# Real queries projected in four parts between the last encoder tiles, with their weights outside the ring

### Which function is being tuned?

```python
def enc(W1, b1, g, be, W2, b2):
    h = gelu(_ln(x @ W1.T + b1, g, be))            # x: (1024, 2048), W1, W2: (2048, 2048)
    return (h @ W2.T + b2).reshape(Bsz, 4, 512)
sr = enc(er_W1, er_b1, er_g1, er_be1, er_W2, er_b2)
si = enc(ei_W1, ei_b1, ei_g1, ei_be1, ei_W2, ei_b2)
qr = heads(sr @ Wq_r.T + bq_r)                     # the real states' queries
qi = heads(si @ Wq_i.T + bq_i)
kr = heads(sr @ Wk_r.T + bk_r)
...
```

### Which lines change?

The query weights (`q`, 0) leave the stream. They are loaded into 8 KB per partition where `x_hi` was, after EI1 is done, and split into halves that stand where `x_hi` and `x_lo` were; the load is issued between EI2 tiles 3 and 4 of the stream and waits for no ring buffer. The four query parts are made after EI2 tiles 4, 7, 10 and 13 (counted from one) instead of in one stretch after tile 6. The conversions on ScalarE and VectorE follow the new order. VectorE makes the selectors before the second weight tile instead of after the fifth, and the mask after three more tiles.

```diff
@@ -42,15 +42,16 @@
 
 
 ER1, EI1, ER2, EI2 = range(4)
-EI2_BEFORE_Q = 6
+
+FIRST_Q = 4
+EVERY_Q = 3
 BIAS_IN_ER1 = 12
 HALVES = 2
 HALF = D // HALVES
 HK = HALF // P
 INT = NT * HALVES
 STREAM = ([(m, k) for m in (ER1, EI1, ER2) for k in range(KT)]
-          + [(EI2, k) for k in range(EI2_BEFORE_Q)] + [("q", 0)] + [(EI2, k) for k in range(EI2_BEFORE_Q, KT)]
-          + [("k", 0), ("q", 1), ("k", 1), ("v", 0), ("v", 1), ("o", 0), ("o", 1)]
+          + [(EI2, k) for k in range(KT)] + [("k", 0), ("q", 1), ("k", 1), ("v", 0), ("v", 1), ("o", 0), ("o", 1)]
           + [("int", t) for t in range(INT)])
 SPLIT = len(STREAM)
 RING = 6
@@ -157,6 +158,9 @@
         m_hi = at_kb("m_hi", 113, [P, 2, DK, TOK], F32R)
         m_lo = at_kb("m_lo", 129, [P, 2, DK, TOK], F32R)
 
+        q0_raw = at_kb("q0_raw", 113, [P, WIDE])
+        q0_lo = at_kb("q0_lo", 113, [P, WIDE], F32R)
+        q0_hi = at_kb("q0_hi", 121, [P, WIDE], F32R)
         a_hi = at_kb("a_hi", 177, [P, 2, NT, DK, P], F32R)
         a_lo = at_kb("a_lo", 145, [P, 2, NT, DK, P], F32R)
         neg_hi = at_kb("neg_hi", 193, [P, NT, DK, P], F32R)
@@ -209,6 +213,7 @@
 
 
         raw_in = [sem(f"raw_in{i}") for i in range(RING + 1)]
+        q0_in, q0_hi_done, q0_lo_done = sem("q0_in"), sem("q0_hi_done"), sem("q0_lo_done")
         hi_done, lo_done, tile_used = sem("hi_done"), sem("lo_done"), sem("tile_used")
 
         first_in, first_hi, first_lo = [sem(f"first_in{j}") for j in range(3)], sem("first_hi"), sem("first_lo")
@@ -335,7 +340,12 @@
                 load_x(3)
                 load(4)
                 load(5)
-                for s in range(RING, SPLIT):
+                for s in range(RING, at(EI2, FIRST_Q)):
+                    load(s)
+
+                sp.wait_ge(*encoded(EI1))
+                sp.dma_start(q0_raw[:, :], io["w_stream"][SPLIT + len(HEAD_TILES)]).then_inc(q0_in, 16)
+                for s in range(at(EI2, FIRST_Q), SPLIT):
                     load(s)
                 for which, (t, _) in HEAD.items():
 
@@ -556,16 +566,22 @@
                 copy_states(0)
                 split(s0 + 2)
                 split_states(0)
-                split(*range(s0 + 3, at("q", 0) + 3))
+                split(s0 + 3)
+                act.wait_ge(q0_in, 16)
+                act.activation(q0_hi[:, :], q0_raw[:, :], ACT.Identity).then_inc(q0_hi_done, 1)
+                split(*range(s0 + 4, s0 + FIRST_Q + EVERY_Q))
                 for mt in range(DK):
                     keep_query(mt)
-                    split(at("q", 0) + 3 + mt)
-                split(*range(at("q", 0) + 7, at("k", 1) + 1))
+                    first = FIRST_Q + EVERY_Q * (mt + 1)
+                    split(*range(s0 + first, s0 + min(first + EVERY_Q, KT)))
+                split(at("k", 0))
 
                 copy_states(1)
+                split(at("q", 1))
                 act.wait_ge(neg_bias_set, 1)
                 keep_key(0, 0)
                 split_states(1)
+                split(at("k", 1))
                 keep_key(0, 2)
                 split(at("v", 0), at("v", 1))
                 keep_key(1, 0)
@@ -862,6 +878,10 @@
                     dve.wait_ge(*((first_hi, j + 1) if j < 3 else (hi_done, 1)))
                     dve.tensor_tensor(w_lo[:, 0, cols], raw[:, 0, cols], w_hi[:, 0, cols].bitcast(F32),
                                       ALU.subtract).then_inc(first_lo if j < 3 else lo_done, 1)
+                dve.wait_ge(ident_set, 2)
+
+                one = [ident[:, t * QUAD:t * QUAD + ROWS].unsqueeze(2).broadcast_to([P, ROWS, P]) for t in range(2)]
+                dve.tensor_tensor(sel[:, :, :], one[0], one[1], ALU.add).then_inc(sel_set, 1)
                 split(1)
                 for i in range(1, 4):
                     split_x(i)
@@ -869,13 +889,10 @@
                 dve.wait_ge(b_hi_done, 1)
                 dve.tensor_tensor(rows[QUAD:QUAD + ROWS, :], b_raw[0:ROWS, :], rows[0:ROWS, :].bitcast(F32),
                                   ALU.subtract).then_inc(b_lo_done, 1)
-                dve.wait_ge(ident_set, 2)
-
-                one = [ident[:, t * QUAD:t * QUAD + ROWS].unsqueeze(2).broadcast_to([P, ROWS, P]) for t in range(2)]
-                dve.tensor_tensor(sel[:, :, :], one[0], one[1], ALU.add).then_inc(sel_set, 1)
+                split(*range(5, 8))
                 dve.tensor_reduce(mask[:, :], ident[:, :].rearrange("p (g b) -> p b g", b=QB), AX_X,
                                   ALU.add).then_inc(mask_set, 1)
-                split(*range(5, at(ER1, KT - 1) + 1))
+                split(*range(8, at(ER1, KT - 1) + 1))
                 for e in range(2):
                     s0 = at((ER1, EI1)[e], KT - 1) + 1
                     done = encoded((ER1, EI1)[e])
@@ -895,9 +912,13 @@
                 s0 = at(EI2, 0)
                 split(s0 + 2)
                 split_states(0)
-                split(*range(s0 + 3, at("k", 1) + 1))
+                split(s0 + 3)
+                dve.wait_ge(q0_hi_done, 1)
+                dve.tensor_tensor(q0_lo[:, :], q0_raw[:, :], q0_hi[:, :].bitcast(F32), ALU.subtract).then_inc(q0_lo_done, 1)
+                split(*range(s0 + 4, at("q", 1) + 1))
                 keep_key(1)
                 split_states(1)
+                split(at("k", 1))
                 keep_key(3)
                 split(at("v", 0), at("v", 1))
                 dve.wait_ge(mask_set, 1)
@@ -1122,11 +1143,15 @@
 
                 def project(name, e, mt, bank, done):
 
-                    s = at(name, e)
-                    tile_ready(s)
+                    if (name, e) == ("q", 0):
+                        pe.wait_ge(q0_lo_done, 1)
+                        wh, wl = q0_hi, q0_lo
+                    else:
+                        s = at(name, e)
+                        tile_ready(s)
+                        wh, wl = w_tile(s)
                     if mt == 0:
                         pe.wait_ge(s_lo_done, DK * (e + 1))
-                    wh, wl = w_tile(s)
                     for kt in range(DK):
                         cols = slice(kt * D + mt * P, kt * D + (mt + 1) * P)
                         last = by_features(ps[:, bank, :], s_hi[e][:, kt, :], s_lo[e][:, kt, :], wh[:, cols], wl[:, cols],
@@ -1298,10 +1323,11 @@
                 encode(ER2, range(5, KT))
                 encode(EI2, range(2))
                 turn_states(0)
-                encode(EI2, range(2, EI2_BEFORE_Q))
+                encode(EI2, range(2, FIRST_Q))
                 for mt in range(DK):
                     project("q", 0, mt, Q_BANK[0][mt], q_done)
-                encode(EI2, range(EI2_BEFORE_Q, KT))
+                    first = FIRST_Q + EVERY_Q * mt
+                    encode(EI2, range(first, first + EVERY_Q))
                 for mt in range(DK):
                     pe.wait_ge(q_free, mt + 1)
                     project("k", 0, mt, K_BANK[0][mt], k_done)
@@ -1422,7 +1448,7 @@
     tiles = {"q": ("Wq_r", "Wq_i"), "k": ("Wk_r", "Wk_i"), "v": ("Wv_r", "Wv_i"), "o": ("Wo_r", "Wo_i"),
              "meas": ("meas_Mr", "meas_Mi"), "post": ("post_W",)}
     stream = []
-    for name, i in STREAM + HEAD_TILES:
+    for name, i in STREAM + HEAD_TILES + [("q", 0)]:
         if name in encoder:
             stream.append(encoder[name][i * P:(i + 1) * P])
         elif name == "top_x":
```

### Where does the old version spend its time?

How to read it: one execution, slowest core, us unless ns; L and a number is a source line. 1 busy time by engine, 2 the same in 40 slices (tenths; PEclk the granted TensorE clock), 3 DMA queues, 4 the chain that set the end, 5 groups by cost and what they waited for, 6 DMA issues and landing times. The chain is left out here.

```text
span 416.4 us, 5180 instructions; the slowest of 8 cores (412.3 to 416.4 us)
## 1 busy us (share of the span) xinstructions
PE 398.2 (96%) x2163; PEld 335.3 (81%) x2163; DVE 299.9 (72%) x281; ACT 271.2 (65%) x291; POOL 11.1 (3%) x20
## 2 busy tenths in 40 slices
PE   2787999999999999999999899999999999999997
PEld 1555888888888888888888788788898899999987
DVE  3479767868959679649546788845979858899650
ACT  4466665899666997459665588767497685343323
POOL 4200000000000000000000000003000000000000
PEclk9998888888888888888899999999999999999999
DMA  8999999999999999999669983061325259892000
GB/s 214 327 349 338 338 343 328 310 308 298 305 338 323 317 292 316 319 331 273 198 183 310 343 275 102 2 173 54 90 93 175 90 166 288 292 275 79 2 2 0
DMA packets 14601, 95.33 MB, mean 229 GB/s; under 512 B 1752, under 2 KB 1753, under 8 KB 3442
## 3 DMA queue, kind: packets, MB, share of 16 engines
q1 hardware_dynamic: 14354, 94.90, 71.6%
q0 software_dynamic: 224, 0.10, 0.3%
HBM read 95.00 MB, written 0.00 MB: 228 GB/s over the span
## 5 line engine op out<-in xcount | busy, mean ns | idle before, releaser
L672 DVE TENSOR_TENSOR w_lo<-raw,w_hi 128x2048 fp32r<-128x2048 f32 x78 | 177.6, 2290 | 56.1 <-ACT w_hi L391 55.9
L391 ACT ACTIVATE w_hi<-raw 128x2048 fp32r<-128x2048 f32 x78 | 149.2, 1923 | 56.3 <-DMA raw<-w_stream 56.1
L1097 PE MATMUL ps<-w_hi,x_hi 128*128 128x512 f32 x124 | 38.1, 435 | 3.7 <-ACT w_hi L391 3.7
L1102 PE MATMUL ps<-w_lo,x_hi 128*128 128x512 f32 x124 | 37.3, 427 | 3.3 <-DVE w_lo L672 3.2
L1097 PE MATMUL ps<-w_hi,h_hi 128*128 128x512 f32 x128 | 37.7, 421 | 0.0
L1102 PE MATMUL ps<-w_lo,h_hi 128*128 128x512 f32 x128 | 37.6, 420 | 0.0
L1099 PE MATMUL ps<-w_hi,h_lo 128*128 128x512 f32 x128 | 37.5, 419 | 0.0
L1099 PE MATMUL ps<-w_hi,x_lo 128*128 128x512 f32 x124 | 37.5, 430 | 0.0
L1097 PEld LDWEIGHTS ps<-w_hi,x_hi 128*128 128x128 f32 x124 | 26.0, 214 | 10.7 <-ACT w_hi L391 4.5
L1102 PEld LDWEIGHTS ps<-w_lo,x_hi 128*128 128x128 f32 x124 | 25.9, 212 | 10.6 <-DVE w_lo L672 5.5
L1099 PEld LDWEIGHTS ps<-w_hi,x_lo 128*128 128x128 f32 x124 | 26.7, 215 | 5.6
(11 more groups left out here) (195 smaller groups left out, 619.4 us busy)
## 6 DMA issues: line engine op xcount, KB each, us to landing
raw<-w_stream SPq DMA_DIRECT2D x78, 1024.0 KB, 7.8
head_top_x<-w_stream SPq DMA_DIRECT2D x4, 1024.0 KB, 10.0
head_meas<-w_stream SPq DMA_DIRECT2D x2, 1024.0 KB, 10.3
x_raw<-xT SPq DMA_DIRECT2D x4, 256.0 KB, 13.3
raw<-w_stream SPq DMA_DIRECT2D x4, 256.0 KB, 6.2
extra_raw<-w_stream SPq DMA_DIRECT2D x1, 1024.0 KB, 5.7
head_x<-xT SPq DMA_DIRECT2D x1, 1024.0 KB, 7.8
head_post<-w_stream SPq DMA_DIRECT2D x1, 1024.0 KB, 9.8
```

What stands on the lines that cost most here:

```text
L391: act.activation(w_tile(s)[0], raw_tile(s), ACT.Identity).then_inc(hi_done, 1)
L672: dve.tensor_tensor(lo, raw_tile(s), hi.bitcast(F32), ALU.subtract).then_inc(lo_done, 1)
L1097: pe.matmul(ps[:, base + j, :], hi[:, k, :], wh[:, j * BANK:(j + 1) * BANK], start=False, stop=False)
L1102: last = pe.matmul(ps[:, base + j, :], hi[:, k, :], wl[:, j * BANK:(j + 1) * BANK], start=False, stop=k == KT - 1)
```

### How fast was the old version?

| | before |
|---|---|
| time, median of 3 | 418.91 us (418.55 to 419.5) |
| profiled execution: its time / span of the slowest core | 418.38 / 416.4 us |
| spans of the 8 cores | 412.3 to 416.4 us |
| TensorE matmul busy | 398.2 us, 96% |
| VectorE busy | 299.9 us, 72% |
| ScalarE busy | 271.2 us, 65% |
| mean granted TensorE clock | 0.923 |
| DMA | 95.33 MB, 229 GB/s over the span |

### Faster or slower?

New time over old: 0.9658, so faster.

| | before | changed |
|---|---|---|
| median of the executions that the first comparison counts | 418.87 us (10) | 404.52 us (3) |
| ratio there, 95% interval | | 0.9658 [0.9639, 0.9677] |
| granted TensorE clock by core, profiled execution | 0.919 to 0.927 on all eight | 0.996 to 1.000 on six, 0.925 and 0.929 on two |
| ratio beside each other later, all cores at 0.98 or more in both | | 0.9987 [0.9971, 1.0004] |

In seven of the ten executions of the changed kernel in that first comparison two to six cores had a lower clock (a mean of 0.86 to 0.93) and it took 424 to 432 us, which makes the plain median of ten 425.12 us; the ratio leaves these out. The profiled execution, 424.84 us, is like them: cores 6 and 7 went down to 0.81 at 189 us.

A forecast was written before the change was run, and what follows sets the result against it. TensorE was taken as the bound, never idle from 40 to 237 us, its work unchanged in amount. Sum: 418.9 - 2.0 - 1.1 + 4.6 + 0.9 = 421.3 us, range 415.8 to 423.0.

The forecast's parts named there:

- that the clock would stand at 0.81 until the transfers stop: Second encoder into the keys: transfers go on among the query parts, so 0.81 lasts about 6 us into the key phase.
- 5.5 us for a later end: Cost of the longer 0.81: 4.6 us more up to the keys and 0.9 us more in 6 us of keys.
- The silent DMA: Before the keys: the clock went to 1.00 only after the DMA fell silent at about 204 us.
- its 4.6 us: Between 207.4 and 238 us: 29.5 us of TensorE work takes 34.1 us at the lower clock.
- The 2.0 us for the wait and the slow matmuls behind it: Around 30 us: moving the selectors wins back 2.0 us of a 2.55 us wait and four half-clock matmuls, an estimate.
- The 1.10 us idle ahead of the keys: At 238 us: TensorE's 1.10 us of idleness behind the late key weights goes.
- The way to a faster kernel that the prediction named: Clock rises at the same place after all, released by query matmuls or lighter conversion: 415.8 us; chance of faster 0.27.

### Why was the prediction wrong?

The prediction said 421.3 us, slower; the kernel took 404.5 us against 418.9 us. **The main cause of the measured difference is TensorE's granted clock in the encoders: 0.81 from about 45 to 206 us on all eight cores of the kernel before, 1.00 in the executions of the changed kernel that are compared.** The keys begin at 225.4 us instead of 239.05 us, and what follows takes as long as before (177.2 us, 177.35 us). The order of the work itself gained nothing that can be measured: run beside each other with all cores of both near 1.00, the changed kernel took 0.9987 [0.9971, 1.0004] of the kernel before. Nor does the change keep the clock up for good: in seven of the first ten executions of the changed kernel two to six cores were down, and these took 424 to 432 us.

- **The step that failed: that the clock would stand at 0.81 until the transfers stop.** The prediction took the fall at about 45 us as given and asked only when it would end; it charged 5.5 us for a later end. In the changed kernel that early fall came on no core that was profiled, and in the executions that the ratio rests on no core was down at all. What the prediction said of the DMA is right: its share from 204 to 206 us went from 0.12 to 0.81, and TensorE no longer saw it silent; yet with the clock at 1.00 there was nothing that a silent DMA could have released.
- **The silent DMA didn't release the clock either.** In the kernel before, the clock rose within some 3 us of the end of the transfers, and the prediction read the one as the cause of the other. In the profiled execution of the changed kernel cores 6 and 7 went down at 189 us; their DMA was silent from 254 to 262 us, and the clock stayed at 0.81 with TensorE fully busy until about 349.6 us. On core 3 of the kernel before, the clock was up again at 205 us while the DMA still worked (a share of 0.45 in the microsecond before, 0.10 in the one behind). What the two kernels have in common is the length: 161 to 162 us at 0.81 on each of the eight cores before, 160 us on these two. So the order seen in the kernel before looks like a coincidence; what ends such a stretch wasn't tested. Nor did a full DMA mean 0.81 there: from 224 to 232 us its share was 1.00 and the clock 1.00. (The prediction began its 4.6 us at 207.4 us; the clock of core 5 rose at 207.75 us, which changes that term by less than 0.1 us.)
- **Why the early fall was gone** is shown only in part. On the two later chips falls went with the place of the selectors and not with the queries. On one, no core was down in six executions with the selectors moved alone, two were down in four of six with the queries changed alone, and in 8 of 16 of the kernel before; on the other, none in twelve of the changed kernel and 12 of 23 of the kernel before. Together, kernels with the 2.6 us wait behind the selectors had cores down in 24 of 45 executions, kernels with no such wait and no other stop put in its place in one of 26 (the one had 33 more matmuls in the first layer). But with the selectors at their old place and made twice, a wait of 5.1 us, cores were down in only one of ten, and in the first comparison they were down in seven of ten with no wait there at all. What brings the clock down isn't settled: 64 us of TensorE without gaps at 1.00 didn't in the execution that was profiled, and a stop of 3.3 us made by a late load didn't in three executions.
- **The 2.0 us for the wait and the slow matmuls behind it.** The wait did shrink from 2.55 to 0.20 us and the half-clock stretch behind it went, but at a clock of 1.00 this term is nothing. A tile comes every 3.08 us (1 MB at 340 GB/s) and takes 2.72 us of TensorE, so what TensorE loses early it catches up while tiles arrive: with the selectors made twice at their old place, so that TensorE waited 5.1 us, the kernel took 1.0012 [0.9996, 1.0029] of the kernel before, and with the selectors moved alone and no wait 1.0045 [1.0027, 1.0064]. What the term is worth at 0.81, where TensorE was never idle, no run shows.
- **The 1.10 us idle ahead of the keys.** It is gone, as said: the keys follow the last tile without a wait. But TensorE now waits 1.00 us at 182 us for the low half of the query weights, which come over the DMA between the tiles.
- **The way to a faster kernel that the prediction named**, 415.8 us, kept the fall too and only let the clock rise at the old place. A kernel that never goes down was in no branch, and the range ended 11 us above the result.

The level of 0.81 in the rows agrees with what the Trainium skill says in "TensorE: Matmul & The Clock Gate", under "Seeing it yourself": a peak-current limit takes TensorE to 13/16 of its clock (81.2%). It says that this takes the whole die; in the profiled execution of the changed kernel cores 6 and 7 were down (0.93 over the execution) while cores 4 and 5 of their die stayed at 1.00, so the measurement decides.

### What carries over to other kernels?

When one kernel's cores are all at a lower granted clock than the other's, the comparison is one of clocks: look at the clock of every core in both before giving a time to the schedule, and run both on a chip where the clock is the same. A low clock that a profile shows is not a constant of the stage: ask of a change whether the fall still happens, and give that a branch and a chance of its own. When one event follows another on every core of one execution, look for an execution in which the first comes without the second: here a silent DMA without a rising clock. An idle stretch of TensorE is worth its length only where TensorE is the bound; where the next tile's arrival is, it is caught up.

### What did the runs show of the hardware that was not expected?

- A stretch at 0.81 lasted 160 to 162 us on all ten cores whose trace has one, in two executions, whether it began at 43 to 46 us or at 189 us and whatever the DMA did in it. One such stretch makes a mean of 1 - 0.19 x 161 / 414 = 0.926, an estimate, and most cores that went down in the other executions show 0.92 to 0.93.
- What such a stretch costs depends on where it lies: 14 us from about 45 us on (418.9 against 404.5 us), some 20 us from 189 us on (cores 6 and 7 took 422.9 and 421.7 us, the other six 399.4 to 403.3 us).
- All eight cores ran the encoders without a fall in twelve of twelve executions of the changed kernel, TensorE 98% busy and the DMA at a share of 1.00 on core 2 from 100 to 180 us, so the fall to 0.81 isn't the price of that load as such.
- Cores went down two by two, neighbours: of the 23 executions of the kernel before on the last chip, ten had exactly two cores down, always 0 and 1, 2 and 3, 4 and 5, or 6 and 7, and two had four.
- After the 5.1 us wait the next matmuls ran at half clock (four in 1.9 us); after the 2.6 us wait core 0 went on at 1.00 in the kernel with the queries changed alone, while core 5 of the kernel before took 1.89 us for four.
